# Attention of 16 heads: values projected per pair of heads in three float32r passes

**Trace summary.** How to read it: one execution, slowest core, us unless ns; L and a number is a source line. 1 busy time by engine, 2 the same in 40 slices (tenths; PEclk the granted TensorE clock), 3 DMA queues, 4 the chain that set the end, 5 groups by cost and what they waited for, 6 DMA issues and landing times. The chain is left out here.

```text
span 1750.2 us, 38372 instructions
## 1 busy us (share of the span) xinstructions
PE 1641.5 (94%) x13186; PEld 1420.8 (81%) x13186; DVE 1118.7 (64%) x2922; ACT 751.9 (43%) x1623; POOL 737.4 (42%) x703
## 2 busy tenths in 40 slices
PE   5799999999999999977589999999999999998897
PEld 2599999999999999963468888888888888887786
DVE  4466556666656665575746666666666666666776
ACT  3343443433433434443424444444444444443664
POOL 2255555555555555653433322222222222226365
PEclk8699999999999999998799999999999999999799
DMA  4200000000000000020001111111111111110001
GB/s 161 114 21 21 20 20 20 20 20 20 20 20 20 20 20 20 4 68 1 21 13 45 45 43 43 43 43 45 45 44 45 44 44 43 43 31 19 1 13 37
DMA packets 41828, 60.21 MB, mean 34 GB/s; under 512 B 6024, under 2 KB 32428, under 8 KB 41520
## 3 DMA queue, kind: packets, MB, share of 16 engines
q1 hardware_dynamic: 41776, 59.54, 11.7%
HBM read 40.64 MB, written 2.10 MB: 24 GB/s over the span
## 5 line engine op out<-in xcount | busy, mean ns | idle before, releaser
L1982 POOL TENSOR_TENSOR c_v<-c_v_raw,c_wv_and_bv 128x512 f32<-128x512 f32 x64 | 81.2, 1268 | 481.1 <-ACT c_v_raw L1823 481.1
L1841 ACT ACTIVATE c_probs<-c_masked_scores,c_minus_max_scaled,rrms 128x256 f32<-128x256 f32 x256 | 151.0, 591 | 98.2 <-DVE c_minus_max_scaled L1943 98.1
L1929 DVE TENSOR_TENSOR c_attnT_lo<-c_ps,c_attnT_hi 128x512 fp32r<-128x512 f32 x64 | 44.3, 692 | 192.2 <-ACT c_attnT_hi L1857 192.2
L103 PE MATMUL a_ps<-a_w_hi,hTh 128*128 128x256 f32 x512 | 150.1, 293 | 8.1 <-POOL a_w_lo L720 8.1
L105 PE MATMUL a_ps<-a_w_hi,hTl 128*128 128x256 f32 x512 | 143.3, 280 | 0.0
L104 PE MATMUL a_ps<-a_w_lo,hTh 128*128 128x256 f32 x512 | 143.3, 280 | 0.0
L645 DVE TENSOR_TENSOR a_k<-a_ps,a_sig_kv 128x512 f32<-128x512 f32 x64 | 44.2, 691 | 149.4 <-ACT a_sig_kv L599 149.4
L599 ACT ACTIVATE a_sig_kv<-a_ps 128x512 f32<-128x512 f32 x128 | 76.6, 598 | 132.6 <-PE a_ps L105 132.6
L1720 PE MATMUL c_ps<-c_wv_and_bv,hTf 128*128 128x128 f32 x1024 | 125.1, 275 | 0.0
L1732 PE MATMUL c_ps<-c_kT_wrapped,c_qT 128*64 128x256 f32 x1024 | 124.6, 385 | 0.0
L1720 PEld LDWEIGHTS c_ps<-c_wv_and_bv,hTf 128*128 128x128 f32 x1024 | 119.9, 192 | 0.2
(11 more groups left out here) (357 smaller groups left out, 5054.0 us busy)
## 6 DMA issues: line engine op xcount, KB each, us to landing
w_landing<-in_w SPq DMA_DIRECT2D x16, 512.0 KB, 3.2
c_v_from_half<-c_v SPq DMA_DIRECT2D x64, 128.0 KB, 2.2
then_keys_norm_and_first<-in_w SPq DMA_DIRECT2D x16, 384.0 KB, 3.0
c_v_from_half<-c_v SPq DMA_DIRECT2D x64, 96.0 KB, 2.2
then_keys_norm_and_first<-in_wqk SPq DMA_DIRECT2D x2, 2056.0 KB, 9.9
BR<-in_wmod SPq DMA_DIRECT2D x2, 1536.0 KB, 9.8
then_keys_norm_and_first<-in_w_ffn SPq DMA_DIRECT2D x16, 192.0 KB, 2.5
wo_landing<-in_wo SPq DMA_DIRECT2D x16, 128.5 KB, 2.1
```

The lines of the kernel that those rows point to most:

```text
L103: pe.matmul(out, lh, rh, start=start, stop=False)
L1841: act.activation(pr[:, t, :], Sm[:, t, :], ACT.Exp, bias=nmq[:, t:t + 1], scale=rr[:, 2, b * T + t:b * T + t + 1], accum_out=den[:, b % 2, ...
L1982: pool.tensor_tensor(v[:, b % 2], v0[:], bcast(wvb[:, D:D + P], 1, T), ALU.add).then_inc(s_v, 1)
```

**Old kernel.**

| | us |
|---|---|
| median of 3 runs | 1748.2 |
| range | 1746.73 to 1748.38 |
| profiled execution, its own time | 1751.97 |
| profiled execution, span of the core | 1750.2 |
| TensorE busy | 1641.5 (94%) |
| weight loads of TensorE | 1420.8 (81%) |
| VectorE busy | 1118.7 (64%) |
| ScalarE busy | 751.9 (43%) |
| GpSimd busy | 737.4 (42%) |

**Computes.**

```python
q = _rmsnorm(x @ wq.T + bq, gq).reshape(B, L, H, D)
k = _rmsnorm(x @ wk.T + bk, gk).reshape(B, L, H, D)
v = (x @ wv.T + bv).reshape(B, L, H, D)
...
mixed = jnp.einsum('blhsc,c->blhs', scores, w_mix[0])
attn = jax.nn.softmax(mixed, axis=-1)
out = jnp.einsum('blhs,bslhd->blhd', attn, v_sh).reshape(B, L, H * D)
return out @ wo.T + bo
```

**Modification.** Two heads make a pair, and the 64 units are walked as (pair, batch element, head of the pair), with N = 8 passes of 8 units. In each unit TensorE projects half of the tokens (two tiles of 128) of the next batch element, for both heads at once: 128 tokens by 256 channels, in three float32r passes over the split input and split value weights (`wv_hi`, `wv_lo`), two units ahead of the use. The weights of the two heads lie in two landing tiles, two sets of query and key weights and two halves of the output weights; the tile `hTf`, no longer an operand, holds the values. The weights of the second head are loaded with those of the first, and staged while the first unit's queries and keys are projected. VectorE writes the keys after its copy of the transposed probabilities instead of ahead of it. In the last pass the residual's two steps are spread over two units.

```diff
         sp.wait_ge(s_G, 2)
         sp.dma_start(land[:, 0:3 * D], a["w1"][0]).then_inc(s_first, 16)
         sp.dma_start(land[:, 3 * D:], a["rows1"][0].partition_broadcast(P)).then_inc(s_first, 16)
+        sp.dma_start(g["land_odd"][:, 0:3 * D], a["w1"][1]).then_inc(s_first, 16)
+        sp.dma_start(g["land_odd"][:, 3 * D:], a["rows1"][1].partition_broadcast(P)).then_inc(s_first, 16)
         sp.dma_start(oland[:], a["wo1"][0]).then_inc(s_first, 16)
         sp.dma_start(cols1[:], a["cols1"]).then_inc(s_first, 16)
         sp.dma_start(tland[:].rearrange("p g n -> p (g n)"), a["w_ffn1"][0]).then_inc(s_first, 16)
-        sp.wait_ge(s_first, 80)
+        sp.wait_ge(s_first, 112)
...
+    wvh = sb("wv_hi", [P, KT, 2 * P], F32R)
+    wvl = sb("wv_lo", [P, KT, 2 * P], F32R)
+    bv = sb("bv", [P, 2 * P])
...
-    v0 = sb("v_raw", [P, T, P])
-    v = sb("v", [P, 2, T, P])
-    vh = sb("v_from_half", [P, 2, T, P])
+    v0 = sb("v_raw", [P, 2, 2 * P])
+    v, vh = (hTf[:, k, :].rearrange("p (n t d) -> p n t d", n=2, t=T) for k in range(2))
...
-    N = H1
+    N = H1 // 2
...
+    order = [(b, r) for b in range(B) for r in range(2)]
...
-        def project_v(h, b, u):
-            reach(pe, s_wv, h + 1)
-            reach(pe, s_v0, u)
-            for t in range(T):
-                c = slice(b * S + t * P, b * S + (t + 1) * P)
+        def project_v(p, b, half, k):
+
+            reach(pe, s_wv, 2 * (p + 1))
+            reach(pe, s_v0, k)
+            for i in range(2):
+                c = slice(b * S + (2 * half + i) * P, b * S + (2 * half + i + 1) * P)
                 for kt in range(KT):
-                    mm = pe.matmul(ps[:, bpv, t * P:(t + 1) * P], hTf[:, kt, c], wvb[:, kt * P:(kt + 1) * P],
-                                   start=kt == 0, stop=kt == KT - 1)
+                    mm = three_pass(pe, ps[:, bpv, 2 * i * P:2 * (i + 1) * P], (hTh[:, kt, c], hTl[:, kt, c]),
+                                    (wvh[:, kt, :], wvl[:, kt, :]), kt == 0, kt == KT - 1)
             mm.then_inc(s_pv, 1)
...
+        def step(p, b, r):
+            j = 2 * b + r
+            u, more = 8 * p + j, not is_last(p, N)
             scores(u)
-            if b == MIX and not is_last(h, N):
+            if j in (5, 6) and more:
                 reach(pe, s_yl, u)
-                mix(h + 1)
+                mix(p + 1, j - 5)
             if not (isinstance(u, int) and u == 0):
-                project_out(h if b else h - 1, u - 1)
-            if not last:
-                project(hn, bn, u + 1, bpq, 0, s_pq, s_q)
-                project(hn, bn, u + 1, bpk, 1, s_pk, s_k)
+                project_out(p if j else p - 1, 1 - r, u - 1)
+            if j < 7 or more:
+                after = (p, b, 1) if r == 0 else (p, b + 1, 0) if b < B - 1 else (p + 1, 0, 0)
+                project(*after, u + 1, bpq, 0, s_pq, s_q)
+                project(*after, u + 1, bpk, 1, s_pk, s_k)
             transpose_probs(u)
-            if not last:
-                project_v(hn, bn, u + 1)
-            if b == MIX and not is_last(h, N):
-                reach(pe, s_mixed, h + 2)
-            attend(b, u)
-
-        project(0, 0, 0, bpq, 0, s_pq, s_q)
-        project(0, 0, 0, bpk, 1, s_pk, s_k)
-        project_v(0, 0, 0)
-        over(nc.tensor, N, lambda h: [step(h, b) for b in range(B)])
-        project_out(N - 1, 4 * N - 1)
+            if b < B - 1 or more:
+                project_v(p if b < B - 1 else p + 1, (b + 1) % B, r, u + 2)
+            if j in (5, 6) and more:
+                reach(pe, s_mixed, 2 * p + j - 2)
+            attend(p, b, r, u)
+
+        project(0, 0, 0, 0, bpq, 0, s_pq, s_q)
+        mix(0, 1)
+        project(0, 0, 0, 0, bpk, 1, s_pk, s_k)
+        project_v(0, 0, 0, 0)
+        project_v(0, 0, 1, 1)
+        reach(pe, s_mixed, 2)
+        over(nc.tensor, N, lambda p: [step(p, b, r) for b, r in order])
+        project_out(N - 1, 1, 8 * N - 1)
...
-        def stage_v(h):
-
-            reach(act, s_wl, 32 * h)
-            reach(act, s_pv, 4 * h)
-            reach(act, s_v, 4 * h)
-            act.copy(wvb[:], land[:, 2 * D:3 * D + P]).then_inc(s_wv, 1)
...
+        def stage_v(p):
+
+            reach(act, s_wl, 64 * p)
+            reach(act, s_pv, 8 * p)
+            for r in range(2):
+                act.copy(wvh[:, :, r * P:(r + 1) * P],
+                         land[r][:, 2 * D:3 * D].rearrange("p (k n) -> p k n", k=KT)).then_inc(s_wvh, 1)
+            reach(act, s_v, 8 * p)
+            for r in range(2):
+                act.copy(bv[:, r * P:(r + 1) * P], land[r][:, 3 * D:3 * D + P]).then_inc(s_wvh, 1)
...
-            if not (is_last(h, N) and b == B - 1):
-                v_raw(u + 1)
+            if b < B - 1 or more:
+                v_raw(u + 2)
+            if j > 5 and more:
+                stage(p + 1, j - 6)
...
             act.copy(yh[:], ps[:, bat, :]).then_inc(s_y, 1)
-            if b == B - 2 and not is_last(h, N):
-                stage_v(h + 1)
-                stage(h + 1)
+            if j == 5 and more:
+                stage_v(p + 1)
 
         stage_v(0)
+        stage(0, 1)
         v_raw(0)
-        over(nc.scalar, N, lambda h: [step(h, b) for b in range(B)])
+        v_raw(1)
+        over(nc.scalar, N, lambda p: [step(p, b, r) for b, r in order])
...
-            if b == MIX and not is_last(h, N):
-                mixed(h + 1)
-            if b == MIX - 1 and not is_last(h, N):
-                scale_rolls(h + 1)
+            if j in (5, 6) and more:
+                mixed(p + 1, j - 5)
+            if j in (4, 5) and more:
+                scale_rolls(p + 1, j - 4)
             if not (isinstance(u, int) and u == 0):
-                sum_out((b - 1) % B, u - 1)
-            if b == 2:
-                ternary_compare(h)
+                sum_out(b if r else (b - 1) % B, 1 - r, u - 1)
+            if j % 4 == 2:
+                ternary_compare(2 * p + j // 4)
             reach(dve, s_exp, 4 * u + 4)
             reach(dve, s_acc, 2 * u - 2)
...
+            dve.reciprocal(rd[:, r, :], den[:, r, :]).then_inc(s_rd, 1)
+            if j < 7 or more:
+                q_out(p if j < 7 else p + 1, 1 - r, u + 1)
             reach(dve, s_attn, u)
             reach(dve, s_tr, 2 * u + 2)
             dve.tensor_copy(pT[:, T:2 * T, :].rearrange("p j n -> p (j n)"), ps[:, bs + 1, :]).then_inc(s_pTd, 1)
-
+            if j < 7 or more:
+                k_out((b + r) % B, 1 - r, u + 1)
+
+        scale_rolls(0, 1)
         q_out(0, 0, 0)
-        k_out(0, 0)
...
+        mixed(0, 1)
+        k_out(0, 0, 0)
+        over(nc.vector, N, lambda p: [step(p, b, r) for b, r in order])
...
-        def v_out(b, u):
-            reach(pool, s_v0, u + 1)
-            reach(pool, s_attn, u - 1)
-            pool.tensor_tensor(v[:, b % 2], v0[:],
-                               bcast(wvb[:, D:D + P], 1, T), ALU.add).then_inc(s_v, 1)
+        def stage_v(p):
+            for r in range(2):
+                c = slice(r * P, (r + 1) * P)
+                reach(pool, s_wvh, 4 * p + r + 1)
+                pool.tensor_tensor(wvl[:, :, c], land[r][:, 2 * D:3 * D].rearrange("p (k n) -> p k n", k=KT),
+                                   wvh[:, :, c].bitcast(F32), ALU.subtract).then_inc(s_wv, 1)
+
+        def v_out(p, b, r, k):
+            reach(pool, s_v0, k + 1)
+            reach(pool, s_wvh, 4 * (p + 1))
+            reach(pool, s_attn, k - r - 2)
+            pool.tensor_tensor(v[:, b % 2, 2 * r:2 * r + 2], v0[:], bcast(bv[:], 1, 2), ALU.add).then_inc(s_v, 1)
...
-            if is_last(h, N):
-                if b == 0:
+            if is_last(p, N):
+                if j == 0:
                     pool.memset(g["sqacc"][:], 0.0).then_inc(s_zsq, 1)
-                else:
-                    residual(b - 1)
+                elif j > 1:
+                    (to_gain, residual)[r](b - 1)
 
         def add_bias(b):
             for t in range(b * T, (b + 1) * T):
                 pool.tensor_tensor(x[:, t, :], x[:, t, :], BR[:, 4, b, :], ALU.add).then_inc(s_xb, 1)
 
-        def residual(b):
-            reach(pool, s_acc, 2 * (4 * (N - 1) + b + 1))
+        def to_gain(b):
+            reach(pool, s_acc, 2 * (8 * (N - 1) + 2 * b + 2))
             for t in range(b * T, (b + 1) * T):
                 pool.tensor_tensor(acc[:, t, :], acc[:, t, :], BR[:, 3, b, :], ALU.mult).then_inc(s_xg, 1)
+
+        def residual(b):
...
+        stage_v(0)
+        stage(0, 1)
+        v_out(0, 0, 0, 0)
+        v_out(0, 0, 1, 1)
+        over(nc.gpsimd, N, lambda p: [step(p, b, r) for b, r in order])
...
+            g["land_odd"] = shared[:, 2 * H1 * (D + 1) - 4 * D:]
```

More of the change, by code:

```diff
@@ L1415, in _ @@
         times_h(1, 2, 3)
-        dve.wait_ge(s_first, 80)
+        dve.wait_ge(s_first, 112)
         dve.scalar_tensor_tensor(rolls, roll[:], first_cols[:, 0, 0:1], first_land[:, 3 * D + P:3 * D + 2 * P], ALU.mult,
@@ L1469, in first_head_key @@
         def first_head_key():
-            act.wait_ge(s_first, 80)
```

(237 more changed lines are left out.)

27 lines of the change are left out of this document (4 added, 23 removed).

**Forecast.** The prediction took TensorE to bound the stage. From 1748.2 us it subtracted 27.5 for the shorter value projection and 1.7 for saved waiting, with opening and tail about cancelling: about 1719 us, range 1712 to 1728.

**Outcome.** Change in run time: -1.6%.

The changed kernel takes 1720.64 us in the median of 4 runs (1718.11 to 1722.61), against 1748.29 us for the kernel before; the ratio is 0.9839, with a 95% interval of 0.9827 to 0.9852. That is 27.65 us less, 1.6 us over the forecast of 1719.

The account below looks back on a forecast made before the run.

Parts of the forecast that it names:

- TensorE bounds the stage: Middle of the stage: TensorE busy all 500 us at clock 1.00, so a shorter sequence shortens each 10.9 us unit equally.
- a projection of 12 matmuls costs 12 x 0.114 = 1.36 us: Value projection in each unit: 1.36 us instead of 1.79, saving 0.43 us in each of 64 units, 27.5 us.
- the opening costs 2 us more and the tail gives it back: Stage start: added mixing product, second value projection and wait, 2 us; residual on GpSimd at the end returns about as much.
- a few tenths of waiting saved give the remaining 1.7 us: Units with much VectorE work: a few tenths of waiting saved supply the rest of the sum, 1.7 us.
- weight loads of 188 ns would not show: Value projection: loads overlap matmuls; otherwise 2.26 us a unit, kernel about 1778 us; slower by over 0.2% given 0.03.
- what lies around the projection is small: Around the projection: small effects; with key writes (1.19 us) after VectorE's copy, the shorter projection still covers the copy.
- The main term: Value projection's saving on TensorE: 0.43 us in each of 64 units, 27.5 us.

**Why the prediction was right, and where it was off.**

The main cause is the shorter sequence on TensorE. TensorE is busy for all of the middle of the stage, so every 0.1 us taken out of a unit counts in each of them. The value projection of a unit went from eight float32 matmuls, 1.79 us, to twelve float32r matmuls of 128 x 256, 1.46 us; from the first transpose to the product behind the projection it is 2.25 us instead of 2.66, and an ordinary unit takes 10.28 us instead of 10.66. With the pairs kept but the values projected in float32 again the kernel took 1745.77 us, 0.25% less than before instead of 1.61% less, so about 24 of the 27.65 us hang on the passes. With one of the three passes taken out, it took 1694.97 us: four matmuls fewer a unit, 0.453 us less. Most of what remains, 2.4 us, is a wait that is gone: in 14 units of the kernel before, the product waited 0.17 us for VectorE's copy of the transposed probabilities, which stood behind the key writes.

The forecast, step by step:

- That TensorE bounds the stage and a shorter sequence shortens the unit by as much: nearly so, 0.38 of 0.41 us, and it still holds with eight matmuls.
- That a projection of 12 matmuls costs 12 x 0.114 = 1.36 us, as in the output projection, and saves 0.43: the eleven behind the first keep that pace exactly. The first takes 0.21 us, of which the transposes ahead give 0.08 back. The saving is 0.41 us there and 0.38 in the unit, and 62 units have it: 23.6 us where the forecast had 27.5 for 64 units. This term was about 4 us too large.
- That the opening costs 2 us more and the tail gives it back: +2.57 and -1.92 in the two traces, the opening at a granted clock of 0.61 before and 0.72 after. In the opening a mixing product and a second value projection were added, and the latter waited for ScalarE to empty its bank. In the tail GpSimd's residual was no longer the last to finish.
- That a few tenths of waiting saved give the remaining 1.7 us: the units with the ternary comparison gave 2.4. Another 0.7 us left the units because a mixing product moved into the opening, where it is part of the 2.57.
- That weight loads of 188 ns would not show, which otherwise would have made it about 1778 us: they last 188 to 189 ns here as well, and the matmuls follow every 0.114 us.
- That what lies around the projection is small: this step weighed the order of the key writes wrongly. The forecast said that the copy of the transposed probabilities is still covered once the order is turned round, and it is. But it counted that order among small things. With the key writes put back ahead of the copy, the kernel took 1733.75 us. That costs 11 us, and it lies in the 16 units in which VectorE also does the ternary comparison: the product waits for the copy, 0.45 to 0.68 us in 15 of them, and the last of them takes 2.4 us more. Before the change nearly every comparison came in a unit that has the mixing products, where TensorE is later by 0.7 us, and the wait there was 0.17 us; in the one without them it was 0.54. With the shorter projection and the keys first it is about 0.60 with the mixing products and 0.67 without. So the shorter projection and the new places of the comparison make that order necessary; it did not change the sum because the change has it.

That the forecast came within 1.6 us is partly luck. The main term was about 4 us too large; the waits gave 0.7 us more than was put down, and what the opening and the tail cost together, 0.7, the mixing product that left the units gave back. The changed stage is 26.0 us shorter in the two traces, the kernel 27.65 by the medians; where the 1.7 us between them come from stays open.

Why two heads are taken together: with the same three passes, but head by head in matmuls of 128 columns, the kernel took 1804.73 us, 3.1% more than before. A float32r matmul of 128 columns takes 0.111 us and one of 256 takes 0.114, so without the pair the passes cost 2.71 us a unit.

By column, float32 takes 0.224 us for 128, and float32r 0.114 for 256: 3.9 times as much. The Trainium skill, on the page FP8 and Floating Point Precision, section TensorE Precision Notes, says that true float32 makes four passes through the array; the trace agrees at these two widths. At 128 columns for both the factor is only 2.0, 0.224 us against 0.111. So in this kernel three passes won at 256 columns, where each costs about a quarter of float32 by column, and lost at 128, where each costs half.

**What to carry to other kernels.**

Price a replaced matmul sequence by the start-to-start pace of the same shape elsewhere in the same trace, with its weight loads, and not by its mean duration or by its arithmetic: a float32r matmul of half the width was no cheaper here. When the bound engine gets shorter, look for the slowest unit, not the mean one: the work that hid behind it must then start earlier, and an engine that is 70% busy on average, as VectorE with the keys written first, can still be late in the units in which it has one task more.

**What the runs showed of the hardware.**

A float32r matmul with its own weight load costs nearly the same at 128 columns as at 256: 0.111 us start to start at 128, 0.114 at 256, and 0.228 at 512, all at a granted clock of 1.00. The Trainium skill, on the page TensorE: Matmul & The Clock Gate, section Back-to-back issue gap, puts the warm gap of an isolated matmul at N / 2.4 + 2.5 ns, which is 109 ns for 256 columns and 216 for 512, close to the trace, and 56 ns for 128. For a stream with weight loads it has about 81 ns at 128 columns and 131 at 512; for float32r the measured 111 and 228 ns decide. The pace at 128 columns is not float32r's alone: the transposes of the float32 probabilities, 128 columns with a weight load each, follow every 0.109 us. Whether the weight load sets it was not tried.
